# First stage: one run of transposes per turn, query's maximum first and the keys last, and output copies ahead of exponentials

## The diff under test

On TensorE `spread_q` moves from before the last attention chunk to behind the first hop half, and `spread_k` from before `attention_out` to behind it, so that 1, 8 and 4 transposes follow each other. `attention_out` waits for each of the four scaled chunks by itself. On ScalarE `outputs` comes ahead of `exponentials`. On VectorE `shifts` comes behind `second_moments`, and `first_residual(n, 0)` ahead of `e_max(n + 1, 0)`.

```diff
@@ ScalarE, turn
                 if before:
                     hop_high(n - 1)
+                outputs(n)
                 if coming:
                     exponentials(n + 1)
-                outputs(n)
-                if coming:
                     e_high(n + 1, 1 - par, 0)
                 s0_high(n, par, 0, before)
@@ VectorE, turn
-                if coming:
-                    shifts(n + 1)
                 if before:
                     hop_low(n - 1)
                 denominators(n)
                 if earlier:
                     second_moments(n - 2)
+                if coming:
+                    shifts(n + 1)
                 if before:
                     hop_out(n - 1, 1 - par, 0, earliest)
+                first_residual(n, 0)
                 if coming:
                     e_max(n + 1, 0)
-                first_residual(n, 0)
                 first_residual(n, 1)
@@ TensorE, attention_out
                 if c == 0:
-                    pe.wait_ge(oT_ready, NN * m + NN)
                     if coming:
...
                 for i in range(NN):
+                    pe.wait_ge(oT_ready, NN * m + i + 1)
                     ins = nc.tensor.transpose(ring[:, OUT_BANK[c], i * P:(i + 1) * P], oT[:, i, c * P:(c + 1) * P],
                                               ident[:])
@@ TensorE, turn
                 attention(n, par, 2)
+                attention(n, par, 3)
+                if before:
+                    hop(n - 1, 1 - par, 0, coming)
                 if coming:
                     spread_q(n + 1)
-                attention(n, par, 3)
-                if before:
-                    hop(n - 1, 1 - par, 0, coming)
+                attention_out(n, 0, coming)
+                attention_out(n, 1, coming)
                 if coming:
                     spread_k(n + 1)
-                attention_out(n, 0, coming)
-                attention_out(n, 1, coming)
                 if before:
                     hop(n - 1, 1 - par, 1, coming)
```

More of the change, by code:

```diff
@@ L737, in turn @@
                 attention(n, par, 2)
-                if coming:
-                    spread_q(n + 1)
                 attention(n, par, 3)
@@ L743, in turn @@
                 if coming:
-                    spread_k(n + 1)
+                    spread_q(n + 1)
                 attention_out(n, 0, coming)
                 attention_out(n, 1, coming)
+                if coming:
+                    spread_k(n + 1)
                 if before:
```

## What the kernel has to compute

```python
q = jnp.einsum('c,bcn->bn', wq, x)
k = jnp.einsum('c,bcn->bn', wk, x)
scores = q[:, None, :] + k[:, :, None]
scores = jnp.where(scores > 0, scores, 0.01 * scores)
att = jax.nn.softmax(scores, axis=-1)
agg = jnp.einsum('bcn,bmn->bcm', x, att)
out = jax.nn.relu(jnp.einsum('oc,bcm->bom', adj, agg) + bm[None, :, None])
x = layernorm(x + out)
# second layer
x = layernorm(x + jnp.einsum('bnf,nm->bmf', x, adj * adj) + bias)
```

## The kernel as it stood

| what | value |
|---|---|
| median of 3 runs | 1830.46 us |
| profiled execution's own time | 1832.27 us |
| its span | 1830.5 us |
| PE busy | 1780.4 us, 97% |
| DVE busy | 1493.7 us, 82% |
| ACT busy | 935.4 us, 51% |
| PE, DVE, ACT, POOL busy in 100 to 200 us | 99.56, 86.89, 81.66, 90.29 us |
| granted clock in 100 to 200 us | 1.00 |
| first and last of the spread_q transposes seen between 100 and 430 us | 107.5, 426.2 us |

### One profiled run, no edit

One profiled execution on the slowest core, in us unless ns is written; L12 is line 12 of the kernel. 1 busy time (PEld: TensorE's weight loads), 2 busy tenths in 40 slices (PEclk: granted clock), 3 DMA queues, 4 the chain that ended last, 5 costly groups with the idle time before them and its releaser, 6 DMA issues.

```text
span 1830.5 us, 32309 instructions
## 1 busy us (share of the span) xinstructions
PE 1780.4 (97%) x8984; PEld 1498.1 (82%) x8984; DVE 1493.7 (82%) x4338; ACT 935.4 (51%) x2075; POOL 731.2 (40%) x815
## 2 busy tenths in 40 slices
PE   6999999999999999999999999999999999999994
PEld 6999999997678888888888877678888888888873
DVE  4888888887488888888888876588888888888875
ACT  5787888885344444444444444344444444444432
POOL 5889899896132222233222222222223322222321
PEclk8999999999999999999999999999999999999997
DMA  2333333345366667666666765266766666676644
GB/s 87 116 115 125 115 115 122 109 146 179 82 133 169 167 161 169 170 151 161 168 166 162 168 179 152 75 173 155 165 162 175 156 167 167 162 164 174 156 133 132
DMA packets 440865, 270.21 MB, mean 148 GB/s; under 512 B 288368, under 2 KB 362864, under 8 KB 440816
## 3 DMA queue, kind: packets, MB, share of 16 engines
q1 hardware_dynamic: 440816, 269.63, 56.0%
HBM read 168.83 MB, written 100.73 MB: 147 GB/s over the span
## 4 chain that ended last, share of the span: by engine, by line
PE 60%; DVE 6%; issue 5%; DMA 2%; POOL 1%; ACT 1%; SPq 0%; ACTq 0%; POOLq 0%; DVEq 0%
PE l_ring L1520 23%; PE l_ring L1562 14%; PE wide L1599 12%; PE l_ring L1566 11%; DMA half_blocks<-l_turned 1%; DVE l_turned L1373 1%; PE l_ring L1545 0%; DVE l_v L1239 0%; DVE l_stats L1314 0%; DVE l_uT L1239 0%; SPq L989 0%; DVE l_s L1312 0%; DVE l_turned L1383 0%; DVE l_t_l L1447 0%; DVE l_half L1393 0%
## 5 line engine op out<-in xcount | busy, mean ns | idle before, releaser
L1083 POOL TENSOR_TENSOR l_kT<-l_kT 128x512 fp32r<-128x512 f32 x64 | 82.8, 1294 | 703.1 <-ACT l_kT L1156 703.1
L1520 PE MATMUL l_ring<-l_wvo,l_xT 128*128 128x512 f32 x1536 | 358.5, 389 | 0.0
L1520 PEld LDWEIGHTS l_ring<-l_wvo,l_xT 128*128 128x128 f32 x1536 | 288.2, 188 | 60.0 <-DVE l_v L1239 0.2
L1120 ACT ACTIVATE l_uT<-l_ring 128x512 fp32r<-128x512 f32 x256 | 151.4, 596 | 271.6 <-PE l_ring L1566 271.4
L1599 PE MATMUL wide<-l_uT,l_xT 128*128 128x512 f32 x1024 | 237.4, 389 | 0.0
L1599 PEld LDWEIGHTS wide<-l_uT,l_xT 128*128 128x128 f32 x1024 | 192.1, 188 | 40.1 <-DVE l_uT L1239 0.2
L1239 DVE TENSOR_TENSOR l_uT<-l_ring,l_uT 128x512 fp32r<-128x512 f32 x256 | 168.2, 677 | 66.7 <-ACT l_uT L1120 63.3
L1520 PE MATMUL l_ring<-l_v,l_kT 128*128 128x512 f32 x768 | 187.9, 394 | 17.0 <-issue 11.8
L691 PE MATMUL wide<-a_y,a_e 128*128 128x258 f32 x1536 | 194.0, 285 | 1.9 <-POOL a_e L329 1.9
L691 PEld LDWEIGHTS wide<-a_y,a_e 128*128 128x128 f32 x1536 | 189.3, 191 | 2.5 <-POOL a_e L329 2.5
L1520 PEld LDWEIGHTS l_ring<-l_v,l_kT 128*128 128x128 f32 x768 | 146.3, 191 | 48.5 <-issue 12.2
(11 more groups left out here) (144 smaller groups left out, 3271.5 us busy)
## 6 DMA issues: line engine op xcount, KB each, us to landing
l_x_tr<-out_x SPq DMA_DIRECT2D x128, 256.0 KB, 4.7
half_blocks<-l_turned SPq DMA_DIRECT2D x256, 128.0 KB, 3.2
l_halfT<-half_blocks SPq DMA_DIRECT2D x64, 512.0 KB, 4.6
l_s<-out_x SPq DMA_DIRECT2D x32, 1024.0 KB, 6.5
out_x<-l_s SPq DMA_DIRECT2D x64, 512.0 KB, 4.9
a_x_in<-in_x SPq DMA_DIRECT2D x32, 512.0 KB, 3.2
a_x_res<-in_x SPq DMA_DIRECT2D x32, 512.0 KB, 4.1
out_x<-a_yout SPq DMA_DIRECT2D x32, 512.0 KB, 2.8
```

Of the source, the lines that this page charges most:

```text
L1083: nc.gpsimd.tensor_tensor(lo, kT[:, b].rearrange("p q x t -> p x q t"), hi.bitcast(F32), ALU.subtract).then_inc(kT_ready, 1)
L1120: nc.scalar.activation(target(name, par)[HI], ring[:, order.bank(name)], ACT.Copy).then_inc(hi_ready, 1)
L1520: ins = nc.tensor.matmul(ring[:, bank], lhs(l, k), rhs(r, k), start=(n == 0), stop=(n == 3 * len(ks) - 1))
```

## Timing with the edit

Slower: a run takes 1.4% more time than it did.

The changed kernel takes 1856.62 us, median of 4 runs (1855.19 to 1857.4), against 1829.25 us for the kernel before in the same comparison: ratio 1.0145, 95% interval 1.0129 to 1.016. It is 27 us slower, where 11 us slower was forecast, and lies outside the range.

What follows compares the result with a forecast made beforehand. TensorE was taken to bound the first stage; a 1.0 us shift against 0.65 us of slack left about 0.35 us a turn, 11 us over some 31 turns, giving 1841 us, range 1832 to 1852.

Steps and rivals of the forecast that it cites:

- Step one: TensorE before the output's transposes: part of the 0.3 us wait a turn may go, but ScalarE's copies start no earlier.
- Step two: VectorE's first e_max of the next turn, behind the late key transposes: from 204.29 to about 205.3, 1.0 us later.
- Step three: From e_max through ScalarE and VectorE's low part to TensorE's fourth y chunk: 0.65 us slack, about 0.35 us wait a turn.

## Afterwards

### Why the prediction was wrong

The direction was right, and so was the origin: the change makes the kernel slower because the key transposes, and behind them the next turn's first `e_max`, come late. The size was wrong, 11 us forecast and 27 us measured, outside the range of 1832 to 1852 us.

**Main cause of the slowdown.** The key transposes stand behind the eight output transposes, and so the next turn's first `e_max` starts 3.55 us after the first hop half instead of 2.22 us. With query's transpose, its maximum and the exponentials all back in their old places and the keys left behind, the kernel was still 1.34% slower (1865.24 against 1843.36 us) and a turn took 13.94 us, against 14.05 us in the changed kernel and 13.27 us before. Query's late transpose and the late exponentials are worth 0.11 us a turn. The delay of 1.33 us turns into time because `e_max` lies on a ring of work that now takes 14.05 us and held the turn; replacing one operation of that ring by one 0.49 us shorter brought the turn to 13.68 us.

**Step one, no gain counted before the output's transposes, since ScalarE's copies bound them: held.** The wait there shrank from 4.5 to 2.8 us in 15 turns, but from the first to the second hop half TensorE takes 3.08 us instead of 2.96 us.

**Step two, "the first e_max moves 1.0 us later": under-sized.** It moved 1.33 us. The start of the keys was right (2.67 us after the hop half, forecast 204.7 - 202.07 = 2.6 us). The step took 0.6 us from their start to `e_max`, which is the modelled duration of the four transposes; the rows of both kernels show more, 203.47 to 204.29, 0.82 us, before and 214.01 to 214.89, 0.88 us, after. The distance between the two starts was there to be read and would have given 3.5 us. The late start itself was put down to the exponentials behind ScalarE's copies, but the eight output transposes do it alone: with the exponentials back in their old place the keys started 2.60 us after the hop half.

**Step three, the path from e_max to TensorE: the step that failed.** The prediction followed `e_max` only through ScalarE's queue and the low part of y to the fourth y chunk, and found 0.65 us of slack and so 0.35 us a turn. In the changed kernel that wait doesn't occur: TensorE waits before the third chunk, for the bank that `hop_out` on VectorE empties behind `e_max`, and runs the fourth without a gap. Only with that bank freed earlier does it wait before the fourth chunk for the low part of y. With the ring below shortened, a turn took 13.68 us, 0.41 us more than before; that this is close to 0.35 us is luck, as that remainder stands before the third chunk and came from a shift of 1.33 and not 1.0 us.

**What it missed.** Another branch leaves the same `e_max`: the rounding and low parts of e on ScalarE and GpSimd, behind them on GpSimd the first normalisation's power, then hop's scaling on ScalarE, its low part on VectorE (`hop_low`), and the first hop half. It takes 10.50 us, and the hop half, the transposes and `e_max` close it to a ring: 10.50 + 3.55 = 14.05 us, the measured turn. With the same 10.50 us the kernel before would have needed an estimated 10.50 + 2.22 = 12.72 us, 0.55 us below the 13.27 us that TensorE takes; a shift of 1.33 us exceeds that by 0.78 us, 24 us in 31 turns. With `hop_out` for that bank moved ahead of the second `e_max` on VectorE the turn stayed at 14.06 us; replacing the power (0.69 us) by a multiplication (0.20 us) brought it to 13.68 us and the ratio from 1.0145 to 1.0053. Both say that this ring was the one that held. At its end the trace shows more than a chain of results: `hop_low` begins at 224.28, but the first of its two instructions ends at 225.24, 0.28 us behind GpSimd's subtraction for s0, which follows the power at once (223.67 + 1.29 = 224.96). So that subtraction lies in the ring too, as the last section tells; no run takes it out.

**The engines' order makes the delay spread.** The delay of one VectorE instruction reaches work that doesn't need it: in the run with the keys between the two output groups VectorE idles 0.76 us in front of `e_max`, and the residuals and `hop_out` behind it come late for TensorE's banks (TensorE waits 0.36 and 0.26 us for them in one turn). The Trainium skill, "PSUM — Partial Sum Buffer", section "Engine vs sequencer instructions", says that the queues of ScalarE, VectorE and GpSimd are strictly first in, first out; the trace agrees, since the first residual, which reads nothing of the keys and whose own transposes ran from 211.09 to 212.07 (a modelled end), starts only at 213.47, behind `e_max`, while VectorE idled until 212.74.

### What to carry to other kernels

When each engine has a fixed order and a turn repeats, find for the moved instruction every branch that leads back to it one turn later, over all engines, and add up its length start to start; the present period less the longest one is the slack, and a single branch with 0.4 us of room says nothing of the others. Read a distance such as "keys to e_max" between the starts in the trace, not from a modelled end. Here four transposes fed a chain over three other engines and eight fed VectorE alone, and the order with the four first was the faster one, although TensorE then waited 0.3 us a turn for the eight.

### What was not expected of the hardware

VectorE's `hop_low`, one instruction of 128 x 256 with two SBUF inputs, takes very different times, with the same shape. The lines of its instructions in 100 to 420 us (duration ns: least, median, most), in the kernel before:

```profile
L585 DVE SCALAR_TENSOR_TENSOR a_hop<-a_hop,a_rstd x48: 470/627/931, 108.0 to 414.3; 128x256 fp32r<-128x256 f32 x48
```

and in the kernel with GpSimd's two `s0_low` in a row beside it:

```profile
L585 DVE SCALAR_TENSOR_TENSOR a_hop<-a_hop,a_rstd x44: 948/1233/1508, 100.6 to 415.7; 128x256 fp32r<-128x256 f32 x44
```

Each `hop_low` instruction that starts while a GpSimd subtraction for s0 runs ends just behind it. In the kernel before, between 100 and 430 us, these are 25 of 50, and each ends 0.28 us after the subtraction does; the other 25 take 0.47 us (median). In the changed kernel it is the same for 23 of 46, and the first of the two takes 0.96 us in the turn from 211.34. In the kernel with two subtractions in a row both instructions are held: GpSimd's end at 220.92 and 222.35, VectorE's at 221.20 and 222.63. GpSimd's second one takes 1.47 us there, its first 1.30 us. In the changed kernel the hold-up lies inside the ring. The Trainium skill, "SBUF — State Buffer", section "SBUF: two separate sides", describes this: a VectorE operation with two SBUF inputs and a GpSimd operation that reads SBUF take a shared port pair as an exclusive lock, and the later one waits. The trace agrees: `hop_low`, which starts later, never ends before the subtraction that was running, and takes up to 1.51 us instead of 0.47 us.
